# Where VectorE adds a tile's attention output, before or behind the first level of the next pick

## The edit

`scale` of the tile before moves from ahead of the pick to behind `top`. The share of a finished pick (`share`) and the two subtractions of a dense pick (`leftd`, `taild`) thereby also stand ahead of it. No instruction is added or removed.

```diff
                 if when == 0:
                     store(held)
                 before = tile_at(s - 1)
-                if before is not None:
-                    scale(before)
                 p, t = pick_at(s - 2)
                 if t == QUAD - 1:
                     share(p)
...
                     if t == 0:
                         dve.wait_ge(t_taken, T_at["sim", p] + 1)
                     top(t, p % 2)
+                if before is not None:
+                    scale(before)
                 if when == 1:
                     store(held)
                 if kind:
```

## The computation

```python
sim = einsum('pbnhd,pkhd->pbnhk', q, pk_keys)          # 2 x 64 similarities, 8 heads
scores, idx = top_k(sim, 16)                           # first level of the pick
score = scores[0][..., :, None] + scores[1][..., None, :]
final_scores, pk_idx = top_k(score, 16)                # second level, of 256 pairs
final_scores = softmax(final_scores)
k = einsum('bnhk,bnhkd->bnhd', kv_scores, keys_table[ind])
v = einsum('bnhk,bnhkd->bnhd', kv_scores, values_table[ind])
attn = softmax(where(causal, einsum('bihd,bjhd->bhij', q, k), neg))
out = einsum('bhij,bjhd->bhid', attn, v)
h = h + out @ Wo
```

## Baseline

| | before |
|---|---|
| time, median of 3 runs | 18272.09 us (18248.9 to 18276.23) |
| profiled execution: its own time | 18259.79 us |
| its span | 18258.1 us |
| TensorE matmul, busy | 11367.0 us (62%) |
| VectorE, busy | 9620.3 us (53%) |
| ScalarE, busy | 6846.2 us (37%) |
| GpSimd, busy | 6937.4 us (38%) |
| mean granted TensorE clock | 0.731 |

### Profiler output for the unedited kernel

One profiled execution on the slowest core, in us unless ns is written; L12 is line 12 of the kernel. 1 busy time (PEld: TensorE's weight loads), 2 busy tenths in 40 slices (PEclk: granted clock), 3 DMA queues, 4 the chain that ended last, 5 costly groups with the idle time before them and its releaser, 6 DMA issues. The chain is left out here.

```text
span 18258.1 us, 136705 instructions
## 1 busy us (share of the span) xinstructions
PE 11367.0 (62%) x38012; PEld 5726.4 (31%) x38012; DVE 9620.3 (53%) x22115; ACT 6846.2 (37%) x13997; POOL 6937.4 (38%) x5868
## 2 busy tenths in 40 slices
PE   2564555555563566676666666676667666666667
PEld 1341222223121133333333333333333333333334
DVE  3328888884856444444444444444444454444441
ACT  0113333331021344444444444444444444444443
POOL 2005675770000433434443443434344443444341
PEclk9557777785775677777777777777777777777776
DMA  0002232230000111111111110111111111111110
GB/s 19 6 7 76 104 115 82 106 111 8 14 6 17 30 31 28 31 30 29 33 30 31 28 34 27 33 29 31 29 30 33 28 34 27 31 29 32 29 28 17
DMA packets 288953, 672.57 MB, mean 37 GB/s; under 512 B 114114, under 2 KB 170993, under 8 KB 253786
## 3 DMA queue, kind: packets, MB, share of 16 engines
q0 software_dynamic: 168448, 338.54, 7.0%
q1 hardware_dynamic: 119818, 326.20, 5.2%
HBM read 647.53 MB, written 8.42 MB: 36 GB/s over the span
## 5 line engine op out<-in xcount | busy, mean ns | idle before, releaser
L2244 POOL DMA_INDIRECT l3m_got<-in_l_table,l3m_row x5120 | 4985.1, 974 | 7157.4 <-ACT l3m_spread L2424 4337.0
L2339 PE MATMUL l3m_acc<-l3m_W,l3m_values 128*128 128x512 f32 x3072 | 2206.1, 807 | 793.1 <-ACT l3m_W L2467 413.4
L2424 ACT ACTIVATE l3m_spread<-l3m_got,l3m_weight 128x128 f32<-128x128 f32 x5120 | 1920.9, 492 | 20.3 <-issue 20.2
L2463 ACT ACTIVATE l3m_V<-l3m_DX,l3k_least 128x512 bf16<-128x512 f32 x1536 | 1053.9, 686 | 2097.5 <-remote 1058.5
L2666 DVE SCALAR_TENSOR_TENSOR tower_h<-l3m_O,l3m_pinv,tower_h 128x64 f32<-128x64 f32 x512 | 145.3, 284 | 3133.4 <-PE l3m_O L2313 2384.1
L2329 PE MATMUL l3m_DX<-l3m_high,l3k_sel 128*128 128x512 bf16 x1536 | 716.9, 467 | 1514.8 <-ACT l3m_V L2463 1298.5
L2467 ACT ACTIVATE l3m_W<-l3m_DX 128x512 f32<-128x512 f32 x1536 | 917.0, 597 | 1974.0 <-PE l3m_DX L2330 1127.6
L2459 ACT ACTIVATE l3m_probT<-l3m_T 128x512 f32<-128x512 f32 (+3 forms) x1280 | 680.0, 531 | 1565.2 <-remote 750.9
L1262 POOL TENSOR_TENSOR m_mul<-m_st,m_wide_c 128x2048 f32<-128x2048 f32 x256 | 1157.8, 4523 | 149.1 <-DVE m_st L1415 142.9
L2313 PE MATMUL l3m_O<-l3m_vo_g,l3m_probT 128*128 128x64 f32 x5440 | 854.5, 305 | 449.7 <-ACT l3m_probT L2459 245.2
L2313 PEld LDWEIGHTS l3m_O<-l3m_vo_g,l3m_probT 128*128 128x128 f32 x5440 | 842.5, 223 | 680.2 <-ACT l3m_probT L2459 331.5
(11 more groups left out here) (677 smaller groups left out, 21379.7 us busy)
## 6 DMA issues: line engine op xcount, KB each, us to landing
m_wide_c<-l1a_c SPq DMA_DIRECT2D x256, 1024.0 KB, 4.7
l3m_got<-in_l_table,l3m_row POOLq DMA_INDIRECT x5120
l3m_values<-in_l_table SPq DMA_DIRECT2D x48, 512.0 KB
l0i_img<-in_l_x SPq DMA_DIRECT2D x4, 1024.0 KB, 8.3
l2r_x<-l2a_hT SPq DMA_DIRECT2D x8, 512.0 KB, 5.5
qp_inw<-in_q_inw SPq DMA_DIRECT2D x1, 2336.0 KB, 7.9
l_kept<-l0t_xt,l0t_row POOLq DMA_INDIRECT x128
l1a_c<-m_mul SPq DMA_DIRECT2D x16, 128.0 KB, 2.6
```

Of the source, the lines that this page charges most:

```text
L2244: pool.indirect_dma_start(got[:, unit % GOT, j, :], None, table, bass.IndirectOffsetOnAxis(ap=row[:, unit // QUAD % RING, unit % QUAD, j:j ...
L2339: pe.matmul(acc[:], values[:, tile, :], W[:], start=(tile == 0), stop=(tile == TILES - 1)).then_inc(blended, 1)
L2424: copy = act.activation(spread[:, unit % 2, :, j], got[:, unit % GOT, j, :], ACT.Copy, scale=weight[:, g % RING, t, j:j + 1])
L2463: act.activation(V[:], DX[:], ACT.Relu, bias=least[:], scale=-1.0).then_inc(lifted, 1)
```

## A guess before measuring

In the last stage TensorE and ScalarE were taken to wait for each other, with VectorE ahead. The sum was 18272 - 15 (fewer waits for the maximum) + 5 (late additions) = 18262 us, between 18,195 and 18,325.

## Timing with the edit

Change in run time: +0.45%.

The changed kernel is slower: 18327.49 us in the median of 15 runs (18259.52 to 18397.4), where the kernel before took 18253.24 us in 15 runs (18195.1 to 18285.03). The ratio is 1.0045, with a 95% interval of 1.0031 to 1.0059, which is about 82 us.

What follows compares the result with a forecast made beforehand.

Steps and rivals of the forecast that it cites:

- slack turned into slack: Last stage: 2.6 us of VectorE's first level moves into its 7.65 us idle time, mostly without gain.
- 15 us of gain: Last stage: ScalarE's exponential waits less for VectorE's row maximum; bounded by 36 us of waits, taken as about 15 us.
- the price of a late addition: Last stage, steps where VectorE arrives late or waits for ScalarE: addition ends about 3 us later, 5 us charged for these.
- the forecast's list of costly steps: Last-stage steps where VectorE arrives late or waits first for ScalarE (shares, rounding of dense picks); 5 us.
- strongest way to the other side: Some 150 last-stage steps, shares or dense roundings: mixing stands 0.6 us for the addition; +90 us, 18,350 us; slower: chance 0.17.

## Review

### Why the prediction was wrong

The forecast was 18,262 us and no change that can be told, with a range up to 18,325 us. Measured were 18327.49 us and a ratio of 1.0045, which is a loss of 0.31% to 0.59%. The sum started from 18272 us, the median of three runs, where fifteen runs of the same kernel give 18253.24 us; so a forecast change of -10 us stands against a measured one of about +74 to +82 us.

**The main cause.** In the steps in which VectorE has no share to take up, the addition now stands behind the first level of the pick, and the last stage runs longer at TensorE's lower clock. The place is shown by runs. With only the steps with a share changed, the kernel took 0.9985 of the time before (0.9968 to 1.0001); with all the others changed, 1.0036 (1.0017 to 1.0055). With the addition behind the share and the dense subtractions but still ahead of the first level, it took 0.9985 (0.9968 to 1.0003). With GpSimd's gathers left out, the addition behind the first level in all steps still cost 55 us (14934.7 against 14879.78 us).

The clock is seen in the traces. The same 38012 matmuls took 71.0 us longer (11438.0 against 11367.0 us busy) in a span that was 65.2 us longer. The table has one profiled execution of each kernel: its span, TensorE's busy time in it, and, counted in the last stage from the first exponential to the last, the time at 1.2 GHz and the time in which TensorE, VectorE and ScalarE all had no instruction on record.

| addition behind the first level | span, us | TensorE busy | at 1.2 GHz | all three still |
|---|---|---|---|---|
| nowhere (the kernel before) | 18258.1 | 11367.0 | 6114.5 | 1544.1 |
| in all steps (the change) | 18323.3 | 11438.0 | 6241.0 | 1598.7 |
| in all steps, the share behind it | 18338.5 | 11417.0 | 6242.4 | 1687.5 |
| in the steps without a share | 18369.7 | 11426.4 | 6268.3 | 1653.0 |
| of these, before a shallow tile | 18307.0 | 11360.2 | 6157.7 | 1608.6 |
| of these, before a deep tile | 18232.8 | 11345.6 | 6077.1 | 1563.8 |
| in the steps with a share | 18204.6 | 11330.3 | 5985.1 | 1494.5 |
| nowhere, but behind share and subtractions | 18244.4 | 11332.7 | 6036.2 | 1587.7 |

In every row the time at 1.2 GHz lies on the same side of the kernel before as the span does. TensorE's busy time doesn't: before shallow tiles it is 6.8 us lower in a span 48.9 us longer. The time in which all three engines stand still also grew, by 54.6 us in the change, but by 43.6 us in the last row too, whose span is shorter. It isn't needed for the loss, as without the gathers, where no standstill reaches 1 us, the time at 1.2 GHz still goes with the span: 1919.9 us in 14848.2 us with the old place, 1993.1 in 14926.8 us with the late place everywhere, 2240.1 in 15013.2 us with it in the steps without a share. But one execution of each kernel shows that clock and time go together, and not which drives the other.

What sets off the lower clock is argued, and not shown. The late addition holds up TensorE's mixing product where it was just in time, and in one step followed without the gathers a mixing held for 1.24 us stood in a step 2.88 us longer, at a clock of 0.5 instead of 1.00. But the holds that are seen don't go with the loss. With only the steps with a share changed there were 12, of 22.2 us, and no loss; with all the others changed 7, of 7.1 us, and the whole loss. The rival, that it costs when VectorE does the first level earlier, was not tested.

**Right: VectorE's wait is slack.** The forecast had most of the change as slack turned into slack. VectorE's wait for the mixing product fell by 1692 us (2384.1 to 692.3 us), and the time didn't fall. The exponential waits for VectorE's row maximum 37.3 us now, 36.0 us before. The 15 us of gain that the forecast took from this last wait didn't come.

**The step that failed: the price of a late addition.** The forecast took the room of the next mixing, "5.1 us after the previous addition", from one deep tile, noted that "shallow tiles have less room", and charged 5 us for all late additions together. The change cost 74 to 82 us, and 0.36% (62 us) came with the steps without a share alone, which the forecast's list of costly steps (those with shares or dense roundings) left out, but for those in which VectorE "arrives late". In the trace after, mixing products are seen waiting for the addition 32 times, for 68.6 us, where none did before. A shallow tile's mixing can start 2.2 us after its exponential, and VectorE's first level puts 2.9 us in front of the addition (8828.13 to 8831.06 in one step followed without the gathers). A second timeline at a shallow tile would have shown that the room is gone.

**The step that was missing: the clock.** The sum charged holds at their own length. It had no term for TensorE's slower matmuls, and in the trace after these are 71.0 us, with 126.5 us more at 1.2 GHz in the stage (6241.0 against 6114.5 us).

**The rival had the size and the wrong place.** The forecast's strongest way to the other side gave +90 us and 18,350 us, by mixing products that wait 0.6 us each in some 150 steps with shares or dense roundings ahead of the addition. The loss was about 82 us. That the size agrees is luck: the steps with a share alone cost nothing, the roundings ahead of the addition cost nothing either as long as the first level stood behind it, and the holds seen come to 68.6 us in 32 places instead of 90 us in 150.

**What stays open.** The steps with a share hold mixing products too, the longest ones, yet changed alone they cost nothing. Without gathers, leaving just them at the old place made the kernel 62 us slower than changing all (14996.6 against 14934.7 us), so the effects don't add up; that kernel spent 247 us more at 1.2 GHz in the stage. Of the steps without a share, those before deep tiles (1.0016, 0.9998 to 1.0034) and those before shallow ones (1.0018, 1.0003 to 1.0033) seem to carry half each, which holds of late additions alone would not give: before deep tiles none is seen. With the gathers it is shown which steps cost; what in them sets off the lower clock is not. In the step followed without them, the late kernel was 2.88 us behind after one step and 1.21 us ahead after four, so single steps tell little of the sum.

### What to carry to other kernels

An engine that waits long and often for the critical one can still be the one that the critical one needs next. Before work is put into its idle time, look at the shortest distance between what it then finishes late and whoever waits for that, over the smallest tiles, not at one typical step. And where TensorE already swings between its two clocks, a small reordering can change how long it spends at each: compare its busy time for the same number of matmuls and its time at the lower clock between two traces, since a loss of this kind needn't show up as idle time. Don't add up the effects of single steps, and don't take one step's loss for the kernel's: a step that lost 2.88 us here was made up for three steps later.

### What the runs showed of the hardware

GpSimd's gathers cost far more than anyone is seen to wait for them. In the trace of the kernel before, ScalarE's weighted copies, the only readers of the gathered rows, have almost no idle time ahead of them (the page's part on groups):

```profile
L2424 ACT ACTIVATE l3m_spread<-l3m_got,l3m_weight 128x128 f32<-128x128 f32 x5120 | 1920.9, 492 | 20.3 <-issue 20.2
```

Yet with all but the first four units of gathers left out the kernel took 14879.78 us instead of 18255.94 us (ratio 0.816, 0.8138 to 0.8182), at a mean granted clock of 0.815 instead of 0.731. TensorE was busy 10231.4 us instead of 11367.0 us. The clocks and busy times are of one profiled execution each. In the kernel before there are stretches in which TensorE, VectorE and ScalarE all have no instruction on record: 173 of 2.5 us or more in the last stage, 808 us together, 165 of them while GpSimd issues gathers. The kernel without gathers has none. One of them, in the timeline:

```profile
13684.93 0.49 PE L2303 MATMUL l3m_T<-tower_ident,l3m_prob 128*128 128x128 f32 x3
13685.35 0.95 POOL L2244 DMA_INDIRECT l3m_got<-in_l_table,l3m_row  x1 [0.30 <-issue]
...
13691.60 0.94 POOL L2244 DMA_INDIRECT l3m_got<-in_l_table,l3m_row  x1 [0.30 <-issue]
13692.28 0.69 ACT L2463 ACTIVATE l3m_V<-l3m_DX,l3k_least 128x512 bf16<-128x512 f32 x1 [7.60 <-remote]
```

From 13685.42 to 13692.28 only the gathers go on, and what ends it is a release that the profile can't name. Why the three engines stand still there was not found.
